# A graph layer and a mixture of experts on one core: the searches of the last twenty node tiles spread differently over GpSimd's blocks

**Profiler page.** The page is one execution under the profiler, slowest core; times in us unless marked ns, Lnnn a source line. Parts: engine busy times, 40 slices in busy tenths (PEclk is TensorE's granted clock), DMA queues, the critical chain, the costliest instruction groups (busy, mean ns, idle before and its releaser), DMA issues.

```text
span 1226.0 us, 26688 instructions
## 1 busy us (share of the span) xinstructions
PE 1083.9 (88%) x6454; PEld 947.5 (77%) x6455; DVE 838.0 (68%) x3161; ACT 649.8 (53%) x1976; POOL 814.2 (66%) x1072
## 2 busy tenths in 40 slices
PE   2006999999999999999999998989999999999954
PEld 2005888878888888888888788889999999999941
DVE  4999899989979998997266801477422222277777
ACT  5854656767576656665666533222222333365544
POOL 4866777777677776776766326656666666667666
PEclk7557999999999999999999999999999999999985
DMA  9985768777866867757811045656777666889963
GB/s 318 277 308 203 267 214 299 290 237 277 302 246 236 306 254 229 276 179 248 268 42 51 25 161 195 221 202 223 236 244 247 222 210 210 278 273 322 301 207 123
DMA packets 131621, 282.79 MB, mean 231 GB/s; under 512 B 26154, under 2 KB 38860, under 8 KB 131398
## 3 DMA queue, kind: packets, MB, share of 16 engines
q1 hardware_dynamic: 94386, 218.39, 51.6%
q0 software_dynamic: 26176, 43.49, 11.7%
q10 hardware_dynamic: 10964, 19.96, 4.7%
HBM read 167.27 MB, written 114.25 MB: 230 GB/s over the span
## 4 chain that ended last, share of the span: by engine, by line
PE 58%; POOL 20%; issue 10%; ACT 5%; DMA 3%; DVE 3%; POOLq 1%; ACTq 0%; SPq 0%; DVEq 0%
PE ps L1451 16%; PE ps L1459 15%; PE ps L1340 8%; POOL mem L750 7%; PE ps L1326 5%; PE ps L1328 5%; PE ps L1437 2%; ACT mem L964 2%; POOL mem L812 2%; POOL mem L814 2%; POOL mem L795 2%; DMA mem<-in_dst_dram,mem 1%; POOL mem L697 1%; PE ps L1330 1%; POOL mem L688 1%
## 5 line engine op out<-in xcount | busy, mean ns | idle before, releaser
L1180 ACT ACTIVATE mem<-ps,mem 128x128 f32<-128x128 f32 x452 | 129.3, 368 | 269.1 <-PE ps L1451 267.1
L1451 PEld LDWEIGHTS ps<-mem 128*128 128x128 f32 x1808 | 218.6, 192 | 14.2 <-issue 7.7
L1451 PE MATMUL ps<-mem 128*128 128x128 f32 x1808 | 222.5, 277 | 5.8 <-issue 4.9
L1459 PE MATMUL ps<-mem 128*128 x904 | 214.2, 380 | 0.5 <-issue 0.5
L1326 PE MATMUL ps<-mem 128*128 128x250 f32 x800 | 206.5, 380 | 7.4 <-ACT mem L1072 6.0
L1548 DVE TENSOR_TENSOR_SCAN mem<-ps,mem 128x80 f32<-128x80 f32 x960 | 208.0, 305 | 0.3
L1552 DVE TENSOR_TENSOR_SCAN mem<-ps,mem 128x80 f32<-128x80 f32 x960 | 207.8, 308 | 0.0
L1328 PE MATMUL ps<-mem 128*128 128x250 f32 x800 | 203.0, 376 | 0.0
L1340 PE MATMUL ps<-mem 128*125 128x256 f32 x800 | 182.4, 381 | 0.7 <-ACT mem L1072 0.7
L1459 PEld LDWEIGHTS ps<-mem 128*128 128x128 f32 x904 | 163.3, 191 | 18.5 <-issue 0.8
L1326 PEld LDWEIGHTS ps<-mem 128*128 128x128 f32 x800 | 151.7, 192 | 26.1 <-ACT mem L1072 7.5
(11 more groups left out here) (318 smaller groups left out, 1679.4 us busy)
## 6 DMA issues: line engine op xcount, KB each, us to landing
mem<-in_L_ffn_w_dram SPq DMA_DIRECT2D x129, 512.0 KB, 9.9
run_sum<-mem SPq DMA_DIRECT2D x80, 480.0 KB
run_max<-mem SPq DMA_DIRECT2D x80, 480.0 KB, 5.7
mem<-in_edge_attr_dram SPq DMA_DIRECT2D x72, 480.0 KB, 7.8
mem<-expert_rows SPq DMA_DIRECT2D x34, 256.0 KB, 5.5
x_rows<-mem ACTq DMA_DIRECT2D x25, 256.0 KB, 2.8
x_normed<-mem ACTq DMA_DIRECT2D x25, 256.0 KB, 4.2
mem<-x_rows SPq DMA_DIRECT2D x25, 256.0 KB
```

Source lines behind the costliest of these rows:

```text
L1180: ins = act.activation(hT[b][:, c, :], bank(2 + b, c * P, (c + 1) * P), ACT.Relu, bias=eb1c[:, bass.ds(e, 1), c])
L1451: ins = pe.matmul(bank(2 + b, f * P, (f + 1) * P), w1now[q][:, c, f * P:(f + 1) * P], XgT[b][:, c, :], start=(c == 0), stop=(c == DC - 1))
L1459: ins = pe.matmul(bank(6 + b, 0, D), hT[b][:, c, :], w(c * D, D), start=(c == 0), stop=(c == FC - 1))
```

**Starting point.**

| | before |
|---|---|
| median of 3 runs | 1230.52 us (1229.48 to 1231.8) |
| the profiled execution's own time | 1227.74 us |
| its span in the trace | 1226.0 us |
| TensorE matmul busy | 1083.9 us, 88% |
| VectorE busy | 838.0 us, 68% |
| GpSimd busy | 814.2 us, 66% |
| ScalarE busy | 649.8 us, 53% |
| chain that ended last | PE 58%, POOL 20%, issue 10%, ACT 5%, DMA 3%, DVE 3% |

**Task.**

```python
col = dst                                    # 100000 sorted node numbers, 6250 nodes
h0 = layernorm(x)
out1 = segment_sum(edge_attr, col, 6250)     # 100000 x 96 edges
cnt  = segment_sum(ones, col, 6250)
out2 = where(cnt > 0, segment_max(edge_attr, col, 6250), 0)
out3 = out1 / maximum(cnt, 1)
h = concat([h0, out1, out2, out3, u[0]], 1)
x = x + relu(h @ W1 + b1) @ W2 + b2 + h0     # 1024 hidden
y = layernorm(x)                             # then 16 experts, the top 2 of a gate, 256 -> 512 -> 256
x = x + layernorm(y + moe(y)) * gamma + beta
```

**Patch.** Four tiles are searched between `norm1(0)` and `cut(0, 0, 0)`, where GpSimd waits for the first block's gathered rows; ScalarE counts these four near the end of its step 0. The other sixteen are searched two per block in blocks 0 to 7, in place of three per block in blocks 0 to 5 and two in block 6. The ring of fetched rows has four slots in place of six. The follow-up work of block 9 (pieces) now also holds that of block 8 (edges), and blocks 10 to 13 keep theirs.

```diff
-    SEEKS = 3
-    SOUGHT = LAST_TILES.stop // SEEKS
+    SEEKS = 2
+    SOUGHT_FIRST = 2 * SEEKS
+    SOUGHT = (LAST_TILES.stop - SOUGHT_FIRST) // SEEKS
...
             def search_later(i):
                 c = LAST_TILES
-                if i <= SOUGHT:
-                    for j in range(SEEKS * i, min(SEEKS * (i + 1), c.stop)):
-                        seek_late(j)
-                elif i == SOUGHT + 2:
+                if i < SOUGHT:
+                    for a in range(SEEKS):
+                        seek_late(SOUGHT_FIRST + SEEKS * i + a)
+                elif i == SOUGHT + 1:
                     pool.wait_ge(late_counted, c.stop)
                     start_edges(pool, op, c)
                     end_edges(c)
+                    start_pieces(pool, op, c)
+                elif i == SOUGHT + 2:
+                    start_rows(pool, op, c)
                 elif i == SOUGHT + 3:
-                    start_pieces(pool, op, c)
+                    next_pieces(pool, op, c)
...
             gather(0)
             norm1(0)
+            for j in range(SOUGHT_FIRST):
+                seek_late(j)
             cut(0, 0, 0)
             join(0, 0, 0)
             gather(1)
...
+            def count_late_row(j, slot, round_):
+                act.wait_ge(late_got[slot], round_ * 16)
+                if not isinstance(j, int) or j:
+                    act.wait_ge(late_counted, j)
+                act.activation(late_junk, SRL[:, slot, :], ACT.Sign, bias=below[:, bass.ds(j, 1)], scale=-1.0,
+                               accum_out=rows_seen[:, bass.ds(j, 1)]).then_inc(late_counted, 1)
+
+            def count_first():
+                for j in range(SOUGHT_FIRST):
+                    count_late_row(j, j, 1)
+
+            def count_late(i, g, b):
+                for a in range(SEEKS):
+                    count_late_row(SOUGHT_FIRST + SEEKS * i + a, SEEKS * b + a, g + 2)
...
-            gnn_step(0, 0, 0)
-            gnn_step(1, 0, 1, seeks=SEEKS)
-            in_pairs(act, SOUGHT, lambda i, g, b: gnn_step(i, g, b, EARLY_M - i, SEEKS), first=2)
-            gnn_step(SOUGHT, SOUGHT // 2, 0, seeks=SEEKS)
-            gnn_step(SOUGHT + 1, SOUGHT // 2, 1, seeks=LAST_TILES.stop - SEEKS * SOUGHT)
+            gnn_step(0, 0, 0, count=lambda i, g, b: count_first())
+            gnn_step(1, 0, 1, count=count_late)
+            in_pairs(act, SOUGHT, lambda i, g, b: gnn_step(i, g, b, EARLY_M - i, count_late), first=2)
+            gnn_step(SOUGHT, SOUGHT // 2, 0, count=count_late)
+            gnn_step(SOUGHT + 1, SOUGHT // 2, 1)
```

More of the change, by code:

```diff
@@ L718, in search_later @@
                     end_edges(c)
+                    start_pieces(pool, op, c)
+                elif i == SOUGHT + 2:
+                    start_rows(pool, op, c)
                 elif i == SOUGHT + 3:
-                    start_pieces(pool, op, c)
+                    next_pieces(pool, op, c)
                 elif i == SOUGHT + 4:
[L722 to L725, removed]
                     pool.wait_ge(pool_ends, 64)
                     edge_counts(pool, op, c)
-                elif i == SOUGHT + 7:
+                elif i == SOUGHT + 5:
                     op(pool.tensor_tensor(tB[:, c], tA[:, c], minus_one, ALU.pow))
@@ L1123, in take_g, with gnn_step @@
                 ins.then_inc(g_out, 1)
-            def gnn_step(i, g, b, to=None, seeks=0):
+            def gnn_step(i, g, b, to=None, count=None):
                 more = not isinstance(i, int) or i + 1 < MACROS
@@ L1154, in gnn_step @@
                     take_x2(i - 1)
-                if seeks:
-                    count_late(i - 1, g - 1 + b, 1 - b, seeks)
+                if count:
+                    count(i - 1, g - 1 + b, 1 - b)
                 take_g(i, g, b)
```

**Forecast.** GpSimd was taken to set the pace of blocks 1 to 6, its searches and gathers carrying the chain of waits. Terms: -5.8 + 1.4 + 0.2 = -4.2 us, so 1226.3 us, range 1222.8 to 1229.8.

**Effect.** Change in run time: -0.43%.

The changed kernel takes 1225.27 us (median of 10 runs, 1223.2 to 1227.35), the kernel before, measured beside it, 1230.41 us: a ratio of 0.9957 with a 95% interval of 0.9948 to 0.9966, or 5.1 us less. The forecast was 1226.3 us, 4.2 us less.

What follows compares the result with a forecast made beforehand.

Steps and rivals of the forecast that it cites:

- The way to the other side that the prediction named: Blocks 1 to 6: TensorE and ScalarE hold them near 25.6 us whatever GpSimd does; about 1233 us; slower overall 0.07.
- That two searches would just fit and three would not: GpSimd per block: two searches (3.04 us, 1.52 each) fit under TensorE in 3.78 us of idle time; three don't.
- 5.8 us shorter: Blocks 1 to 6: gain from one search fewer in blocks 0 to 5, out of about 7.0 us lost.
- setting about 1.2 us of it aside: Block 3, partly at granted clock 0.94: about 1.2 us of its excess left in place as TensorE's own.
- the 24.45 us that the forecast took: Per-block time against which blocks 1 to 6 lose, from two search-free blocks of 24.40 and 24.52 us.
- the charge for the four early searches: Before the first `cut`: searches need 6.7 us against a 5.35 us wait, so `cut` comes about 1.4 us later, paid.
- 0.89 us to start: Early searches before the first `cut`: time they need to start, as the gather after vector work shows.
- ScalarE did have room for the four counts: Block 0: ScalarE was said to have idle time for the four counts.
- The 0.2 us for block 9: Block 9: edges (2.6 us) and pieces (1.6 us) together need about its idle time; 0.2 us charged.
- That the later blocks would only shift: After the searched blocks: later waits shift with the blocks; no time charged.

Runs made afterwards that it cites:

- second trace: The changed kernel as it is, run again beside the follow-up runs: 1224.95 us (6 runs), against 1230.43 us for the kernel before.

**Why the prediction was right, and which of its terms were off.**

The main cause of the measured 5.1 us is the one that the prediction named. In the kernel before, GpSimd set the pace of blocks 1 to 5: three searches per block did not fit beside its gathers and joins under TensorE's work. With one search fewer in each of them, blocks 1 to 6 take 148.55 us in place of 153.70 (148.34 in a second trace), and GpSimd waits for ScalarE's eviction ahead of `add_rows`, its first work in a block, in blocks 1 to 7, 6.6 us in all, where it waited 0.6. Putting one search per block back into blocks 0 to 5, on GpSimd alone and with nobody using its rows, raised the time from 1224.95 to 1229.67 us and the six blocks to 152.62 us. The rival that ScalarE's shorter list of counts gave the time fell: with one count more per step the kernel took 1224.97 us, and the six blocks 148.67. The way to the other side that the prediction named, that TensorE and ScalarE hold these blocks near 25.6 us whatever GpSimd does, did not come either: they came out at 24.8 (148.55 / 6).

That two searches would just fit and three would not was read from the idle time of GpSimd in the blocks that had two or none. It held: with two per block GpSimd is idle 0.34 to 1.06 us ahead of blocks 2 to 8, less than the 1.52 us of a third.

The prediction had blocks 1 to 6 become 5.8 us shorter, and that was too much. Trace against trace they are 5.15 and 5.36 us shorter, 0.4 to 0.7 less than forecast. But block 3 ran at a granted clock of 0.94 in the one execution profiled before and took 26.72 us; with three searches at a clock of 1.00 it took 25.82. So some 0.9 us of its excess belonged to that execution and not to the searches, and setting about 1.2 us of it aside was sound. The other two traces with three searches per block, the one with the search put back and the one with six early searches, have no such dip and take 152.62 and 152.23 us. Against these the gain is 3.7 to 4.3 us, 1.5 to 2.1 less than forecast. The pace did not come down to the 24.45 us that the forecast took: TensorE's waits for ScalarE in this stretch fell from 5.2 us to 1.6, not to nothing. With the search put back they are 5.2 us again.

The step that failed is the charge for the four early searches, which stand ahead of the first `cut`, GpSimd's first work on the first block's gathered rows: "It is on the chain, so that is paid", 1.4 us. Two things were wrong in it. The delay was too large: the first of the four was given 0.89 us to start and started after 0.20, so that the searches hold `cut` up by 0.8 us. (In the second trace it is 1.4 us later, but 0.6 of that was there before the searches.) And the delay was not paid: block 1 starts at 131.16 and 131.86 us, against 131.38 before, which in the second trace is less than the 0.6 us that were there already. Nor was it paid with the search put back, block 0's among them: there 0.8 us were there already, and block 1 starts 0.4 us later, at 131.78. The chain of waits ran through that `cut`, but one stage on, GpSimd waited 2.62 us for the second block's gathered rows, and that wait took up the delay. Six more searches ahead of the first `cut` of the kernel before made this plain: the `cut` came 4.04 us later, the wait at the second `cut` vanished, block 1 came 1.93 us later, and the time rose by 1.5 us. The slack is about 2.1 us; four searches stay within it, six don't. ScalarE did have room for the four counts: 3.00 us of waiting for TensorE follow them.

That the forecast came within 0.9 to 1.3 us of the measured 5.1 and 5.5 is in part luck, as the blocks were counted too high and the `cut` too dear, in opposite directions. The search put back accounts for 4.7 us; no run shows where the remaining 0.8 us lie (that kernel against the kernel before, 0.1 to 2.3 us by its interval).

The 0.2 us for block 9, where two pieces of follow-up work now stand together, was right for that block: it takes 24.65 and 24.63 us in place of 24.47, and GpSimd has no idle time left there. But block 8, which lost its follow-up work, takes 23.93 and 23.79 us in place of 24.52, and blocks 7 to 9 together take 73.13 us in both traces in place of 73.39, so on balance nothing was paid. That the later blocks would only shift fits: from block 7 to the last `add_rows` it is 452.65 us before, and 451.51 and 451.45 with the change, and a dip of the granted clock near 685 us makes one block of the trace before 1.6 us longer (30.34 against 28.70).

The spans of the two traces differ by 2.2 us only, while the medians differ by 5.1. The profiled execution of before was faster than all its timed runs, with 488.3 us from the last `add_rows` to the end; five other traces, two of them of kernels that search three times per block, have 490.8 to 492.6. A comparison of spans alone would have hidden more than half of the gain.

The trace gives a search 1.21 us on GpSimd and, in the view of its line in the kernel before, 3.4 to 7.3 us from issue to landing. The Trainium skill ("Perfetto Trace Analysis", section "Summary: the profiler window per engine type") says that the window of a DMA issued by GpSimd ends when its descriptors are written, and leaves out the moving of the data. This trace agrees in that the window is the shorter by 2 us and more. What a search takes of GpSimd's time is the 1.52 us of issuing, whether anyone waits for the rows or not, as the run with the unused search shows; about 0.9 us of it made each of blocks 1 to 5 longer (128.09 us in place of 123.63 and 123.50), and the rest filled time in which GpSimd had waited.

**What to carry to other kernels.**

When an engine in program order is late by a little in every round, count its issues: here a gather of 125 short rows costs its issuer 1.52 us, and one more in each of six rounds cost 4.7 us in all. Move such issues into a wait of the same engine, and compare its length with theirs; a small overrun may still be free if the engine waits for something else one step later, so follow the delay to the next wait before charging it. Compare medians with medians: the one execution that was profiled can be the luckiest of its kernel.

**What the runs showed of the hardware that was not expected.**

A later issue did not make a later landing in the changed kernel. The last gather of the second block was issued at 105.50 us in the kernel before, at 106.16 in the changed kernel and at 109.94 in the kernel before with six more searches ahead of the first `cut`, and the `cut` behind it started at 112.02, 111.76 and 113.83 us: 6.5, 5.6 and at most 3.9 us after the issue. In the changed kernel the 16 DMA engines were busy 98 to 99% of the time from 100 to 108 us (the share is the last number but one):

```profile
100.00:104.00 4.00, 2.57 (x11) 2.18 (x12) 4.00 (x20) 1.76 (x6) 3.28 (x3) 1.00 0.99 350
104.00:108.00 4.00, 4.00 (x11) 3.20 (x11) 4.00 (x20) 1.69 (x6) 3.37 (x4) 1.00 0.98 333
```

SyncE issues eight stores of running sums from 97.0 us on, so it is likely that the gather waits behind these in the DMA engines. With the six more searches the engines were busy only 32% from 108 to 112 us, which fits. But no run took the stores away, so this is not shown.

The granted clock that is recorded for the first stages had no visible part in the time: of the ten runs of the changed kernel, those with a mean clock of 0.94 to 0.95 took 1223.2 to 1227.35 us, and those with 0.98 took 1223.68 to 1225.63. The matmuls there took the same time: the first eight of block 0 run as two groups of four of 2.03 and 1.87 us, in the trace before at a recorded clock of 0.50 (1.2 GHz) and in the first trace of the changed kernel at 1.00 (2.4 GHz).
